# A message-passing layer on one core: raw rows gathered ahead of the table, the layer norm split over two chunks, and a finer end

### What is the reference?

```python
# 12500 nodes x 128 features, 400000 edges sorted by receiver (dst), 8 radial centres, MUL = 32
h = silu(silu(emb(edge_length) @ mlp_w0 + mlp_b0) @ mlp_w1 + mlp_b1)
w = (h @ mlp_w2 + mlp_b2).reshape(-1, 4, 32)          # weights of every edge
xs = s @ W_up0 / sqrt(32)                              # scalar and vector parts of every node,
xv = einsum('nmc,mk->nkc', v, W_up1) / sqrt(32)        # projected: the "table"
ss, vv = xs[src], xv[src]                              # one gathered row per edge
m0, m3 = w[:, 0] * ss, w[:, 3] * (einsum('emc,ec->em', vv, Y1) / sqrt(3))
m1 = w[:, 1][:, :, None] * ss[:, :, None] * Y1[:, None, :]
m2 = w[:, 2][:, :, None] * vv
msg = segment_sum([m0, m3, m1, m2], dst)               # sums per receiving node
out = layernorm(x + project_out(msg) / 16)             # over the 128 features of a node
```

### Which lines change?

The source rows of the first three chunks are loaded, cast, transposed and made into index columns before anything else. The first 42 gathers (both halves of chunk 0 and the first of chunk 1) read x instead of the table, and POOL no longer waits for the table before them but after them. The 42 gathered tiles are transposed, projected and copied back into `rows` in twelve further groups, eight of them before the first hidden layer and four at the start of chunk 1; the steps of `edge_columns(0)` are put between the first groups. The mask of `w0_groups` is made by POOL up front and applied by DVE, in place of two selects on POOL. In the layer norm of a chunk, DVE makes the statistics after the second half of the messages, ACT takes the square root at the start of the next chunk, and DVE ends the rows between the halves of that chunk; the first tile is taken in chunk 16. The last chunk works in five parts (two and three) where it had three (one and two), its normalization falls away from it, and the last three tiles are loaded with one DMA and normalized together.

```diff
-
-
-LAG = 18
-EARLY = CHUNKS - LAG
+RAW = ((0, 0), (0, 1), (1, 0))
+RAW_GROUPS = 4
+FIRST = 3
+
+
+LAG = 16
+EARLY = CHUNKS - LAG - 1
...
-END_PARTS = ((0, 8, 2), (8, HALF_V, 2))
-assert 2 * LAST_B <= HALF_V and CHUNKS % 2 == 0 and NODE_GROUPS % RING == 0 and LAG % 2 == 0
+LAST_PARTS = (((0, 8, 1), (8, HALF_V, 2)), ((0, 8, 2), (8, 12, 2), (12, HALF_V, 2)))
+assert 2 * LAST_B <= 8 and CHUNKS % 2 == 0 and NODE_GROUPS % RING == 0 and LAG % 2 == 0
...
-            for c in (0, 1):
+            for c in range(4):
                 body(c // 2, c % 2, c, False)
-            with eng.Fori(1, LAG // 2) as k:
+            with eng.Fori(2, LAG // 2) as k:
                 body(k, 0, None, False)
                 body(k, 1, None, False)
-            with eng.Fori(LAG // 2, CHUNKS // 2 - 2) as k:
+            for c in range(LAG, LAG + 2):
+                body(c // 2, c % 2, c, True)
+            with eng.Fori(LAG // 2 + 1, CHUNKS // 2 - 2) as k:
                 body(k, 0, None, True)
                 body(k, 1, None, True)
...
+        def raw_groups(first, end):
+
+            for i, (c, h) in list(enumerate(RAW))[first:end]:
+                for j in range(RAW_GROUPS):
+                    yield NODE_GROUPS + 1 + RAW_GROUPS * i + j, c, h, 4 * j, min(4 * j + 4, HALF_V)
+
+        def raw_done(c, h):
+
+            return NODE_GROUPS + 1 + RAW_GROUPS * (RAW.index((c, h)) + 1)
...
+            sp.dma_start(src_first[:, :, :], src2[0:FIRST * V, :].rearrange("(c t) p -> t c p", t=V))\
+              .then_inc(first_loaded, 16)
...
+            def save_turn(turn, half):
+                sp.wait_ge(turn_ln[4], turn + 1)
+                sp.dma_start(out[bass.ds(turn * P, P), :], ln_out[half][:, :]).then_inc(ln_saved[half], 16)
...
-                if norms:
+                if norms and has_next(at):
                     sp.dma_start(ln_in[b][:, :], node_sum[bass.ds((c - LAG) * P, P), :]).then_inc(ln_loaded[b], 16)
...
-                if norms:
-                    sp.wait_ge(turn_ln[4], c - LAG + 1)
-                    sp.dma_start(out[bass.ds((c - LAG) * P, P), :], ln_out[b][:, :]).then_inc(ln_saved[b], 16)
+                if norms and from_chunk(at, LAG + 1) and has_next(at):
+                    save_turn(c - LAG - 1, 1 - b)
...
+            sp.dma_start(tail_in[:, :, :],
+                         node_sum[EARLY * P:NODE_TILES * P, :].rearrange("(t p) f -> p t f", p=P))\
+              .then_inc(tail_loaded, 16)
...
-            for ring in range(RING):
-                pool.wait_ge(proj_saved[ring], 16 * (NODE_GROUPS // RING) + (32 if ring == 0 else 0))
-
             def chunk(k, b, at, norms):
                 c = 2 * k + b
-                pool.wait_ge(idx_ready, c + 1)
+                if from_chunk(at, FIRST):
+                    pool.wait_ge(idx_ready, c - 1)
+                else:
+                    pool.wait_ge(first_idx, 1)
+                column = idx_third if at == 2 else idx[b]
                 for h in range(2):
+                    if at is not None and (at, h) == (RAW[-1][0], RAW[-1][1] + 1):
+                        for ring in range(RING):
+                            pool.wait_ge(proj_saved[ring], 16 * (NODE_GROUPS // RING) + (32 if ring == 0 else 0))
+                    rows_of = x if at is not None and (at, h) in RAW else table
...
-                        at_end = at == CHUNKS - 1 and h == 1 and v - HALF_V >= END_PARTS[1][0]
-                        pool.indirect_dma_start(rows[b][h][:, v - h * HALF_V, :], None, table[:, :],
-                                                bass.IndirectOffsetOnAxis(ap=idx[b][:, v:v + 1], axis=0))\
-                            .then_inc(end_gathered if at_end else gathered[b][h], 16)
+                        part = sum(v - h * HALF_V >= v0 for v0, _, _ in LAST_PARTS[1][1:])
+                        at_end = at == CHUNKS - 1 and h == 1 and part > 0
+                        pool.indirect_dma_start(rows[b][h][:, v - h * HALF_V, :], None, rows_of[:, :],
+                                                bass.IndirectOffsetOnAxis(ap=column[:, v:v + 1], axis=0))\
+                            .then_inc(end_gathered[part - 1] if at_end else gathered[b][h], 16)
...
+            pe.wait_ge(first_cast, 2)
+            for c in range(FIRST):
+                last = nc.tensor.matmul(row_ps[:, c * V:(c + 1) * V], src_first_f[:, c, :], row_select[:, :],
+                                        start=True, stop=True)
+            last.then_inc(first_transposed, 1)
...
+            def transpose_edges(g, c, h, v0, v1):
+                if v0 == 0:
+                    pe.wait_ge(gathered[c][h], 16 * HALF_V)
+                if (c, h) == RAW[2] and v0 == 0:
+                    pe.wait_ge(hid_copied, 16)
+                    pe.wait_ge(w_used, 8)
+                pe.wait_ge(xT_copied, g - 1)
+                for i, v in enumerate(range(v0, v1)):
+                    last = nc.tensor.transpose(hid_ps[g % 2][:, i * P:(i + 1) * P], rows[c][h][:, v, :], ident[:, :])
+                last.then_inc(xT_ready, 1)
+
+            def project_edges(groups):
+                before = None
+                for g, c, h, v0, v1 in groups:
+                    transpose_edges(g, c, h, v0, v1)
+                    if before is not None:
+                        project_nodes(g - 1, (g - 1) % 2, before)
+                    before = [P] * (v1 - v0)
+                project_nodes(g, g % 2, before)
+                pe.wait_ge(xT_copied, g + 1)
+                pe.wait_ge(proj_copied, g + 1)
...
+                if at == 1:
+                    project_edges(raw_groups(2, 3))
...
+            project_edges(raw_groups(0, 2))
+            pe.wait_ge(const_step, W0_MADE)
             hidden(0, 0, 0, 0)
+            pe.wait_ge(const_loaded, 16 * CONST_DMAS)
             hidden(0, 0, 0, 1)
+            pe.wait_ge(const_step, CONST_STEPS)
             each_chunk(pe, chunk)
...
+            def copy_edges(g, c, h, v0, v1):
+                act.wait_ge(proj_ready, g + 1)
+                nc.scalar.activation(rows[c][h][:, v0:v1, :].rearrange("p v f -> p (v f)"),
+                                     w_ps[g % 2][:, 0:(v1 - v0) * P], ACT.Copy).then_inc(proj_copied, 1)
...
+                if at == 1:
+                    for group in raw_groups(2, 3):
+                        copy_edges(*group)
+                if norms and from_chunk(at, LAG + 1):
+                    deviation(turn_ln, c - LAG - 1)
...
-                if norms:
-                    deviation(turn_ln, c - LAG)
...
             cast_rows(0, 1, 1)
-            edge_norms(0)
-            gaussians(0)
-            act.wait_ge(const_step, CONST_STEPS)
+            act.wait_ge(const_step, WUP)
+            for i, group in enumerate(raw_groups(0, 2)):
+                copy_edges(*group)
+                if i == 1:
+                    edge_norms(0)
+                if i == 3:
+                    gaussians(0)
+            act.wait_ge(const_loaded, 16 * CONST_DMAS)
             silus(0, 0, 0)
...
-            for i in range(TAIL):
-                deviation(tail_ln, i)
+            act.wait_ge(tail_ln[1], 1)
+            nc.scalar.activation(tail_sd[:, :], tail_var[:, :], ACT.Sqrt).then_inc(tail_ln[2], 1)
...
+            dve.wait_ge(first_transposed, 1)
+            for c, column in enumerate((idx[0], idx[1], idx_third)):
+                last = nc.vector.tensor_copy(column[:, :], row_ps[:, c * V:(c + 1) * V])
+            last.then_inc(first_idx, 1)
...
+                parts = LAST_PARTS[h] if at == CHUNKS - 1 else ((0, HALF_V, 1),)
                 in_parts = at == CHUNKS - 1 and h == 1
-                parts = END_PARTS if in_parts else ((0, HALF_V, 1),)
                 m_blocks = msg[h][:, :, :].rearrange("p v (k f) -> p v k f", f=MUL)
-                done = 6 * n
+                done = 6 * n + (2 * len(LAST_PARTS[0]) - 1 if in_parts else 0)
                 for part, (v0, v1, stride) in enumerate(parts):
                     tiles = slice(v0, v1, stride)
-                    if part == 1:
-                        dve.wait_ge(end_gathered, 16 * len(range(v0, v1, stride)))
+                    if part > 0 and in_parts:
+                        dve.wait_ge(end_gathered[part - 1], 16 * len(range(v0, v1, stride)))
                     elif in_parts:
                         dve.wait_ge(gathered[b][h], by_pool(k, b, h) + 16 * len(range(v0, v1, stride)))
+                    elif at is not None and (at, h) in RAW:
+                        dve.wait_ge(proj_copied, raw_done(at, h))
...
+                if at == 1:
+                    for g, _, _, v0, v1 in raw_groups(2, 3):
+                        copy_xT(g, g % 2, n=(v1 - v0) * P)
                 if has_next(at):
                     edge_columns(*nxt, at_next)
                 window_place(k, b, at)
                 messages(k, b, at, 0)
-                if norms:
-                    turn = 2 * k + b - LAG
-                    dve.wait_ge(ln_loaded[b], 16 * (k - LAG // 2 + 1))
```

(172 more changed lines are left out.)

40 lines of the change are left out of this document (16 added, 24 removed).

### Where does the old version spend its time?

One profiled execution on the slowest core, in us unless ns is written; L12 is line 12 of the kernel. 1 busy time (PEld: TensorE's weight loads), 2 busy tenths in 40 slices (PEclk: granted clock), 3 DMA queues, 4 the chain that ended last, 5 costly groups with the idle time before them and its releaser, 6 DMA issues. The chain is left out here.

```text
span 3942.5 us, 71709 instructions
## 1 busy us (share of the span) xinstructions
PE 3078.0 (78%) x15508; PEld 2005.4 (51%) x15508; DVE 2659.9 (67%) x6621; ACT 1545.5 (39%) x2549; POOL 2902.8 (74%) x3087
## 2 busy tenths in 40 slices
PE   6777777777878787778788777878787787878777
PEld 5554444544555555455555555545454554555454
DVE  5665665666666767676666777667666766766677
ACT  3332333344344434444443444444334444433443
POOL 3777777777777777777777777777777777777774
PEclk8998898899998999898898999999899999999899
DMA  7222222222222222222222222222222222222221
GB/s 224 61 59 60 61 61 56 63 64 64 63 62 63 64 65 65 64 65 62 62 65 64 64 64 65 64 63 65 64 65 64 65 64 63 65 64 65 64 65 52
DMA packets 264472, 264.09 MB, mean 67 GB/s; under 512 B 117911, under 2 KB 215138, under 8 KB 264274
## 3 DMA queue, kind: packets, MB, share of 16 engines
q0 software_dynamic: 98272, 201.46, 19.9%
q1 hardware_dynamic: 151488, 55.12, 5.6%
q10 hardware_dynamic: 14642, 6.85, 0.6%
HBM read 241.32 MB, written 28.21 MB: 68 GB/s over the span
## 5 line engine op out<-in xcount | busy, mean ns | idle before, releaser
L626 POOL DMA_INDIRECT rows<-projected,idx x3071 | 2898.2, 944 | 989.5 <-issue 921.3
L773 PE MATMUL win_ps<-msg,one_hot 128*64 128x256 f32 x6250 | 868.5, 413 | 0.0
L946 ACT ACTIVATE h<-hid_ps,bias 128x448 f32<-128x448 f32 x896 | 555.9, 633 | 670.7 <-PE hid_ps L733 379.0
L752 PE MATMUL w_ps<-w_diag,h 128*128 128x256 f32 x3136 | 811.2, 379 | 0.0
L733 PE MATMUL hid_ps<-h,w_diag 128*128 128x448 f32 x896 | 539.9, 690 | 340.3 <-ACT h L946 340.3
L1221 DVE TENSOR_TENSOR msg<-w_ps,rows 128x256 f32<-128x256 f32 (+1 forms) x896 | 344.4, 384 | 656.9 <-PE w_ps L752 656.9
L729 PE MATMUL hid_ps<-emb,w_groups 128*128 128x224 f32 x1792 | 498.2, 443 | 319.1 <-DVE emb L1145 302.4
L773 PEld LDWEIGHTS win_ps<-msg,one_hot 128*64 128x64 f32 x6250 | 423.5, 145 | 560.3 <-issue 423.5
L752 PEld LDWEIGHTS w_ps<-w_diag,h 128*128 128x128 f32 x3136 | 579.8, 191 | 107.5
L729 PEld LDWEIGHTS hid_ps<-emb,w_groups 128*128 128x128 f32 x1792 | 412.6, 241 | 414.5 <-issue 353.3
L748 PE MATMUL w_ps<-b_rows,ones_bf 128*128 128x512 bf16 (+1 forms) x896 | 317.7, 355 | 178.5 <-DVE msg L1230 173.1
(11 more groups left out here) (128 smaller groups left out, 2396.4 us busy)
## 6 DMA issues: line engine op xcount, KB each, us to landing
stage<-projected SPq DMA_DIRECT2D x6048, 0.5 KB
rows<-projected,idx POOLq DMA_INDIRECT x3071, 2.5
stage<-projected ACTq DMA_DIRECT2D x864, 0.5 KB
old_sum<-node_sum SPq DMA_DIRECT2D x112, 64.0 KB
node_sum<-new_sum SPq DMA_DIRECT2D x112, 64.0 KB
ln_in<-node_sum SPq DMA_DIRECT2D x98, 64.0 KB, 1.9
node_sum<-in_x SPq DMA_DIRECT2D x1, 6250.0 KB, 22.9
out_nodes<-ln_out SPq DMA_DIRECT2D x97, 64.0 KB
```

The costliest lines, as they stand in the source:

```text
L626: pool.indirect_dma_start(rows[b][h][:, v - h * HALF_V, :], None, table[:, :], bass.IndirectOffsetOnAxis(ap=idx[b][:, v:v + 1], axis=0))\
L752: last = nc.tensor.matmul(bank[:, 2 * P * j:2 * P * (j + 1)], h2[b][:, t * P:(t + 1) * P], w2_diag[:, :], start=False, stop=j == len(pairs ...
L773: last = nc.tensor.matmul(win_ps[s * WINDOW:(s + 1) * WINDOW, 0:MSG], one_hot[b][:, v, :], msg[h][:, v - h * HALF_V, 0:MSG], start=v < 2, ...
L946: nc.scalar.activation(to[:, i * HCOL:(i + 1) * HCOL], hid_ps[n % 2][:, 0:HCOL], ACT.Silu, bias=bias01[:, layer:layer + 1]).then_inc(hid_c ...
```

### How fast was the old version?

| | before |
|---|---|
| median of 3 runs | 3935.97 us (3934.89 to 3936.07) |
| profiled execution | 3944.28 us, span 3942.5 us |
| POOL busy (3087 instructions) | 2902.8 us, 74% |
| PE busy | 3078.0 us, 78% |
| DVE busy | 2659.9 us, 67% |
| ACT busy | 1545.5 us, 39% |
| first and last POOL gather start | 54.1 us, 3907.1 us |

### Faster or slower?

| | before | changed |
|---|---|---|
| median | 3935.43 us (3934.02 to 3936.07, 4 runs) | 4075.15 us (4074.09 to 4085.4, 4 runs) |
| profiled execution, span | 3944.28 us, 3942.5 us | 4075.56 us, 4073.8 us |
| POOL busy | 2902.8 us | 2901.3 us |
| PE busy | 3078.0 us | 3110.4 us |
| DVE busy | 2659.9 us | 2657.0 us |

A forecast was written before the change was run, and what follows sets the result against it. The prediction took POOL's gather stream to bound the kernel, with a head of 54, a stream of 3853 and an end of 35 us. Gains of 9 + 16 + 12, or 37 us, off 3936 gave 3899 us, range 3884 to 3917.

The forecast's parts named there:

- the head: Before chunk 3 of POOL's gathers: start near 8 us, index column near 150 where needed at 159, gaining about 9 us.
- the stream of gathers behind it: POOL's gathers after the head: splitting the norm over two chunks regains 16 us of 19 us waiting for index columns.
- the end: After the last gather: batched norms, one load for four and no norm in the last chunk gain 12 us.
- nearly all is regained: POOL's waits for index columns from chunk 18 on: of 19 us, splitting the norm over two chunks regains 16 us.
- The slower case that was named: First chunks: raw gathers and twelve extra groups delay them by over 50 us, little regained later, 3950 us; slower had chance 0.03.

The follow-up runs named there:

- run 300: Not a follow-up run: words from "loops that run 300 to 312 instructions a turn", the count of SP's instructions executed in a loop turn; no kernel or time belongs to it.

### Why was the prediction wrong?

It forecast 3899 us from three gains: 9 us in the head (up to chunk 3 of POOL's gathers), 16 us in the stream of gathers behind it and 12 us at the end. The kernel took 4075.15 us, where the kernel before took 3935.43.

**The main cause.** SP's loop over the chunks (a turn of it is two chunks) came to stand at a place of its program from which each turn fetches instructions again: five packets of the instruction queue a turn, where there were none. From the last DMA of one turn to the first of the next, over the jump back, 4.21 us pass on average, where it was 0.91. SP's loads feed ACT, and ACT's offsets feed SP, in a ring that had about no slack against POOL: a turn of two chunks went from 68.79 to 72.94 us, and POOL's waits for index columns from 34.5 to 196.2 us. With the loop moved on by 190 increments of an unused semaphore on SP, and otherwise unchanged, the changed kernel took 3904.67 us, beside 3951.18 us of the kernel before on the same chip. The kernel before, with its loop moved by 70 such increments, took 4172.97 us, beside 3938.85. The cost can be taken away and put in with no other edit, so it is shown.

**The step that failed.** The sum had a head, a stream and an end, and in the stream only terms that the change aims at: "nearly all is regained". It had no term for what unrolled code does to the loop behind it, and none for SP, which stood in no row that it used; both were put at nothing without a reason. In the trace, POOL's waits behind chunk 3, beyond ordinary issue, were to fall from 19.4 us to about 3 and rose to 161.4. The trace of the kernel before had the sign of it. Its first loop, for the chunks without norms, paid 5.3 to 5.9 us at every jump and hid most of it, as the other engines were ahead of POOL; its second, for the chunks with norms, paid 0.9. So it was to be seen that loops differ in this way, and the diff showed that both would move.

**The slower case that was named** (raw gathers and extra groups delay the first chunks by over 50 us) did not come. The head ended earlier, not later.

**Head: right in sum.** Forecast: the gathers start near 8 us, POOL waits for the index column of chunk 3 until about 150 us, where it needed it at 159, and 9 us are gained. Measured: start at 5.6 us, column at 148.96, chunk 3 from 149.98 instead of 159.21 us, so 9.2 us. The terms inside were roughly right as well: the first gather from the table started at 61.4 us instead of 54.1, after 3.56 us of waiting for it, and the hidden layer at 73.2 instead of 66.4 (forecast about 70). A start 48 us earlier gives 9, since POOL must wait for the work of PE and DVE ahead of that column, which comes 12 us later than before (148.96 instead of 137.01). The prediction named one wait for this; there are two, one of 20.81 us ahead of chunk 2, which it did not have, and 15.90 us ahead of chunk 3.

**Stream: right in size without the jump, in part for another reason.** Forecast 16 us, from the norm in the middle of a chunk, to which it put POOL's waits for index columns "from chunk 18 on". In the changed kernel with its loop moved, the gathers from chunk 3 to the last took 3877.5 - 149.02 = 3728.5 us, where they took 3747.9: 19.4 us, and POOL waited for no column after chunk 3. That is the whole of what it waited there before, beyond ordinary issue. But 7.1 us of it (1.68 at 606.6 us ahead of chunk 16, 5.37 at 680.6 us ahead of chunk 18) came before the first norm, which began at 732.8 us:

```profile
L626 POOL DMA_INDIRECT rows<-projected,idx x476: 938/944/953, 159.2 to 759.7; - x159
...
  DVE idx L1105: 8.3, 4
```

So the norm can't be their cause. They came at the end of the kernel before's first loop, whose turns took SP 72.4 us with the dear jump, against 68.7 for POOL's 55 gathers. In the changed kernel this loop jumps in 1.1 us; with the second loop moved, its turns take SP 66.9 us, and the waits are gone. Some 7 of the 19.4 us are thus most likely luck of the place too. How much of the rest the split norm brings alone was not run, so that it is the cause is argued, not shown.

**End: right in sum, once the dear jump is gone.** Forecast 12 us. With the loop moved, 23.8 us pass from the start of the last gather to the end, where it was 35.4: 11.6 us. The timeline of its end shows the norms batched:

```profile
3896.39 0.68 DVE L1535 BATCH_NORM_STATS2 tail_stat<-tail_in 128x6 f32<-128x128 f32 x3 [4.70 <-DMA tail_in<-node_sum]
3897.11 0.31 DVE L1538 BATCH_NORM_AGGREGATE tail_mv<-tail_stat 128x2 f32<-128x6 f32 x3
3897.46 0.17 DVE L1540 TENSOR_SCALAR tail_var<-tail_mv 128x3 f32<-128x3 f32 x1
3897.66 0.20 ACT L1115 ACTIVATE tail_sd<-tail_var 128x3 f32<-128x3 f32 x1 [4.21 <-DVE tail_var L1540]
3897.89 0.17 DVE L1542 RECIPROCAL tail_rs<-tail_sd 128x3 f32<-128x3 f32 x1 [0.27 <-ACT tail_sd L1115]
3898.11 0.86 DVE L1545 TENSOR_SCALAR tail_out<-tail_in,tail_mv,tail_rs 128x128 f32<-128x128 f32 x3
```

From the first statistics to the last row 2.6 us pass, where four norms in a row took 6.2 (forecast 2.5). In the changed kernel as it is, the end gained only 1.8 us, since DVE was further behind POOL there: its last window sum but one (`new_sum`) began 13.05 us after the start of the last gather, where it was 3.47 us with the loop moved.

**The sum.** With the loop moved, chunk 3 begins at 149.02 us, so the head gains 10.2 us there, and 10.2 + 19.4 + 11.6 is 41.2 us, the difference of the spans 3942.5 and 3901.3. In the kernel as changed the gains are more than lost again to a cost that none of its three ideas brings.

### What carries over to other kernels?

When an edit unrolls, adds or removes instructions ahead of a loop, compare the gap at each engine's jump back before and after, and the packets of the instruction queue; do so for an engine that only issues DMAs as well. Count instructions in the trace, as they run, and not in the program as built: here a loop of 171 ran 300. A loop whose turn is as long as that of the engine which sets the pace has no room for even 3 us. A few idle instructions ahead of the loop, put where the engine waits anyway, test this in one run and may also be the cure.

### What did the runs show of the hardware?

A jump back in SP's program (from the last DMA of a turn to the first of the next) took 0.9 to 1.1 us in six places and on average 3.4 to 5.5 us in five, with loops that run 300 to 312 instructions a turn, and the expensive ones came with five packets of the instruction queue in each turn, where the others had none (in a whole execution 33 where neither of SP's two loops over chunks pays, 58 to 61 where only the one without norms does, 251 and 279 where the one with norms does). The packets are 8 KB, as 2.06 MB in 251 of them tells, and within a turn they start about 128 instructions apart (when SP is at its 59th and 187th in the changed kernel). A place is here the number of SP's instructions ahead of the loop, counted as they ran and each loop once. The eleven places (332, 588, 703, 705 and 1177 were dear, 604, 633, 743, 889, 1006 and 1367 were not) fit blocks of 128 instructions, of which a loop may touch three but not four; that 703 would be dear was foretold, by a rule of the same form. Five packets a turn are what such a loop would fetch if its four blocks and the one behind them came anew each time; that is a reading of the count and was not tested. The rule is read from SP alone and from about one size of loop.

The Trainium skill, in "Runtime: NRT & Kernel Launch", section "Instruction fetch mechanics", says that a taken branch whose target is outside the current window of two pages has to fetch it before the engine goes on. The same section of the Trainium skill gives such a page as 16 KiB or 256 instructions. This case's traces agree with the stall, which the gap of 4.21 us and the packets in it show. They do not agree with the page size: the packets are 8 KB and follow each other 128 instructions apart, and no placing of pages of 256 parts the places that paid from the others. Placed so that the loops at 703, 705 and 1177 touch three such pages, those at 332 and 588 touch two, and yet paid 5.2 to 6.0 us. The measurement decides.

The price also depended on the place: the loop without norms paid 5.3 to 5.9 us at 332, where it stands in the kernel before, and 3.4 to 3.6 us at 705. The traces show where the difference lies. In both SP stands 2.6 us right behind the branch. At 332 the next block begins one to three instructions into the loop by the rule above, and SP stands again, 2.0 us ahead of its 4th instruction, with a packet of the queue starting there. At 705 the next block begins 12 to 14 instructions in, and the second stop, ahead of the 15th, is 0.35 us, outside the gap.
